# Cross attention with one shared key head: softmax taken in one pass, V·Wo made one layer ahead, and a new interleaving of two streams

### What is the reference?

```python
xn, cn = layer_norm(x, ln_g, ln_b), layer_norm(context, cln_g, cln_b)
q = (xn @ Wq).reshape(b, n, 16, 64).transpose(0, 2, 1, 3) * 64 ** -0.5
k, v = split(cn @ Wkv)                                # 64 context rows, 64 columns each
attn = softmax(einsum('bhid,bjd->bhij', q, k))
out = einsum('bhij,bjd->bhid', attn, v).transpose(0, 2, 1, 3).reshape(b, n, 1024) @ Wo
h, gate = split(xn @ Wff1)                            # 512 columns each
return out + silu(gate) * h @ Wff2
```

### What was edited?

The change makes the scores once, with queries on the partitions. VectorE finds the maximum, subtracts it, sums the exponentials and normalises them in units of 512 columns (four per stream); ScalarE takes the exponential in place. The normalised probabilities are transposed and multiplied by V·Wo (`vw`, 1,024 columns), which L1f now makes beside K·Wq and which is kept in the place of L0f's expert weights. For that reason a stream's first copy of `vw` waits until the other stream's L0f matmuls are done. L1f's copy of the transposed x in bank 2 waits for `vw`. The feed-forward pieces of L2x are placed between the attention pieces, on two banks, with the same `Silu` activation. The constant `sel2` and its load go. The strings of turns are new for every engine and for all layers.

```diff
 def norm_tensor(nc, pe, K, S, L):
     pe.wait_ge(S.V.sem, S.V.at(L, "xn"))
+    if L == "L1f":
+        pe.wait_ge(S.A.sem, S.A.at(L, "vw1"))
...
 def l1f_tensor(nc, pe, K, S, L, before):
-    nc.tensor.matmul(S.bank(2)[0:64, 0:64], S.cnT[:], wv, start=True, stop=True)
-    nc.tensor.matmul(S.bank(2)[64:128, 0:64], S.cnT[:], wv, start=True, stop=True).then_inc(T.sem, T.hit(L, "kv"))
+    nc.tensor.matmul(S.bank(2)[0:64, 0:64], wv, S.cnT[:], start=True, stop=True)
+    nc.tensor.matmul(S.bank(2)[64:128, 0:64], wv, S.cnT[:], start=True, stop=True).then_inc(T.sem, T.hit(L, "kv"))
...
+    nc.tensor.matmul(S.bank(2), S.vpair[:], K.w("L2x", "wo")[:, 0:512], start=True, stop=True)\
+        .then_inc(T.sem, T.hit(L, "vw0"))
+    yield
+    pe.wait_ge(A.sem, A.at(L, "vw0"))
+    nc.tensor.matmul(S.bank(0), S.vpair[:], K.w("L2x", "wo")[:, 512:1024], start=True, stop=True)\
+        .then_inc(T.sem, T.hit(L, "vw1"))
...
 def l1f_scalar(nc, act, K, S, L, before):
+    act.wait_ge(S.other.T.sem, S.other.T.at("L0f", "y"))
+    for n, bank in enumerate((2, 0)):
+        yield
+        act.wait_ge(T.sem, T.at(L, "vw%d" % n))
+        nc.scalar.activation(S.vw[:, n * 512:(n + 1) * 512], S.bank(bank), ACT.Copy).then_inc(A.sem, A.hit(L, "vw%d" % n))
...
 def l2x_tensor(nc, pe, K, S, L, before):
-    for t in range(TILES):
-        ins = nc.tensor.transpose(S.misc_bf[:, t * P:(t + 1) * P], S.nm2[:, t].rearrange("p j s -> p (j s)"),
-                                  K.ident_bf)
...
-            nc.tensor.matmul(out, S.kw[:, a * P:(a + 1) * P], S.xnT[:], start=True, stop=False)
-            ins = nc.tensor.matmul(out, K.sel2[:, a], S.nmT[:], start=False, stop=True)
...
-                ins = nc.tensor.matmul(S.bank(n)[:, (a - a0) * 130:(a - a0 + 1) * 130], S.ef[:, a * SEQ + t * P:][:, 0:P],
-                                       S.vpair[:], start=True, stop=True)
...
+        pe.wait_ge(V.sem, V.at(L, "p", u))
...
+        for a in range(4):
+            ins = nc.tensor.transpose(S.bank(2)[:, a * P:(a + 1) * P], S.e[:, u, a * P:(a + 1) * P], K.ident)
...
+            ins = nc.tensor.matmul(S.misc[:, t * P:(t + 1) * P], S.eT(u)[:, a * P:(a + 1) * P],
+                                   S.vw[:, (first + a) * P:(first + a + 1) * P], start=u % 2 == 0 and a == 0, stop=u == 3 and a == 3)
...
 def l2x_vector(nc, dve, link, K, S, L, before):
+        nc.vector.tensor_reduce(S.negm2[:, u], scores(u), X, ALU.max, negate=True).then_inc(V.sem, V.hit(L, "max", u))
...
+        nc.vector.tensor_tensor(wide(u), scores(u), S.negm2[:, u].unsqueeze(2).to_broadcast([P, 8, KEYS]), ALU.add)\
...
+        nc.vector.tensor_reduce(S.total[:, u], wide(u), X, ALU.add).then_inc(V.sem, V.hit(L, "sum", u))
...
+        nc.vector.reciprocal(S.total[:, u], S.total[:, u]).then_inc(V.sem, V.hit(L, "rec", u))
...
+        nc.vector.tensor_tensor(wide(u), wide(u), S.total[:, u].unsqueeze(2).to_broadcast([P, 8, KEYS]), ALU.mult)\
```

More of the change, by code:

```diff
@@ L948, in l0f_gpsimd, with add_output @@
     yield
-def add_output(nc, dve, S, L, y):
-    dve.wait_ge(S.T.sem, S.T.at(L, "y"))
+def add_output(nc, dve, S, L, y, *last):
+    dve.wait_ge(S.T.sem, S.T.at(L, *(last or ("y",))))
     nc.vector.tensor_tensor(S.x[:], y[:, 0:SEQ].rearrange("p (t d) -> p t d", d=P), S.x[:], ALU.add)\
         .then_inc(S.V.sem, S.V.hit(L, "x"))
-L1F_PLAN = dict(tensor=["up0", "up1", "y", "cT", "kv", "kw"], scalar=["r0", "r1", "cnT", "kc", "kwc"],
+L1F_PLAN = dict(tensor=["up0", "up1", "y", "cT", "kv", "kw", "vw0", "vw1"],
+                scalar=["r0", "r1", "cnT", "kc", "kwc", "vw0", "vw1"],
                 vector=["cvar", "xq", "cn", "h0", "h1", "x"], gpsimd=["crstd"])
@@ L1022, in l1f_scalar @@
         nc.scalar.activation(S.kpair[r, r], S.bank(1)[r, 0:KEYS], ACT.Copy)
-        ins = nc.scalar.activation(S.vpair[r, 65 * half:65 * half + 64], S.bank(2)[r, 0:64], ACT.Copy)
+        ins = nc.scalar.activation(S.vpair[r, r], S.bank(2)[r, 0:64], ACT.Copy)
     ins.then_inc(A.sem, A.hit(L, "kc"))
@@ L1071, in l1f_gpsimd @@
     yield
+UNITS = 4
 L2X_PLAN = dict(
     gpsimd=[],
[L1076 to L1081, removed]
+    vector=[("max", 0), ("max", 1), ("sub", 0), ("sub", 1), ("sum", 0), ("max", 2), ("rec", 0), ("sub", 2), ("p", 0),
+            ("sum", 1), ("max", 3), ("rec", 1), ("sub", 3), ("p", 1), ("sum", 2), ("h", 0), ("rec", 2), ("h", 1),
+            ("p", 2), ("h", 2), ("sum", 3), ("h", 3), ("rec", 3), ("p", 3), "x"],
+    scalar=[("e", 0), ("e", 1), ("e", 2), ("eT", 0), ("e", 3), ("eT", 1), ("g", 0), ("g", 1), ("g", 2), ("eT", 2),
+            ("g", 3), ("eT", 3)],
+    tensor=[("s", u) for u in range(UNITS)]
+    + [("ff", 0), ("turn", 0), ("ff", 1), ("o", 0), ("turn", 1), ("o", 1), ("ff", 2), ("turn", 2), ("ff", 3), ("o", 2),
+       ("turn", 3), ("o", 3)])
 def l2x_gpsimd(nc, pool, K, S, L, before):
@@ L1094, in l2x_tensor @@
     pe.wait_ge(A.sem, A.at(before, "xnT"))
-    for u in range(4):
+    for u in range(UNITS):
         t, first = u // 2, 4 * (u % 2)
-        if u == 3:
+        if u >= 2:
             yield
[L1099 to L1102, removed]
+            pe.wait_ge(V.sem, V.at(L, "sub", u - 2))
+        nc.tensor.matmul(S.bank(u % 2), S.xnT[:, t * P:(t + 1) * P], S.kw[:, first * P:(first + 4) * P],
+                         start=True, stop=True).then_inc(T.sem, T.hit(L, "s", u))
@@ L1124, in l2x_tensor @@
[L1124 to L1132, removed]
-                ins = nc.tensor.matmul(S.bank(n)[:, (a - a0) * 130:(a - a0 + 1) * 130], S.ef[:, a * SEQ + t * P:][:, 0:P],
-                                       S.vpair[:], start=True, stop=True)
[L1135 to L1150, removed]
+    def turn(u):
+        yield
+        pe.wait_ge(V.sem, V.at(L, "p", u))
+        if u:
+            pe.wait_ge(A.sem, A.at(L, "eT", u - 1))
+        for a in range(4):
+            ins = nc.tensor.transpose(S.bank(2)[:, a * P:(a + 1) * P], S.e[:, u, a * P:(a + 1) * P], K.ident)
+        ins.then_inc(T.sem, T.hit(L, "turn", u))
@@ L1151, in l2x_tensor, with ff, output @@
+    def ff(c):
+        yield
+        if c < 2:
+            pe.wait_ge(V.sem, V.at(L, "sub", c + 2))
+        else:
+            pe.wait_ge(V.sem, V.at(L, "h", c - 2))
+        for i in range(2):
+            ins = nc.tensor.matmul(S.bank(c % 2)[:, i * SEQ:(i + 1) * SEQ], W(L, "w1")[:, i * 512 + c * P:][:, 0:P],
                                    S.xnT[:], start=True, stop=True)
         ins.then_inc(T.sem, T.hit(L, "ff", c))
+    def output(u):
+        t, first = u // 2, 4 * (u % 2)
         yield
+        pe.wait_ge(A.sem, A.at(L, "eT", u))
+        for a in range(4):
+            ins = nc.tensor.matmul(S.misc[:, t * P:(t + 1) * P], S.eT(u)[:, a * P:(a + 1) * P],
+                                   S.vw[:, (first + a) * P:(first + a + 1) * P], start=u % 2 == 0 and a == 0, stop=u == 3 and a == 3)
+        ins.then_inc(T.sem, T.hit(L, "o", u))
@@ L1154, in l2x_tensor, with down @@
+    def down(t):
+        for c in range(4):
+            nc.tensor.matmul(S.misc[:, t * P:(t + 1) * P], S.ff(c)[:, t * P:(t + 1) * P],
+                             W(L, "w2")[:, c * P:(c + 1) * P], start=False, stop=t == 0 and c == 3)
+    yield from ff(0)
+    yield from turn(0)
+    yield from ff(1)
+    yield from output(0)
+    yield from turn(1)
+    yield from output(1)
+    yield from ff(2)
+    yield from turn(2)
+    yield from ff(3)
     yield
     pe.wait_ge(V.sem, V.at(L, "h", 3))
[L1156 to L1162, removed]
@@ L1163, in l2x_tensor, with exp @@
-    ins.then_inc(T.sem, T.hit(L, "y"))
+    down(0)
+    yield from output(2)
+    down(1)
+    yield from turn(3)
+    yield from output(3)
     yield
 def l2x_scalar(nc, act, K, S, L, before):
[L1169 to L1174, removed]
+    T, V, A = S.T, S.V, S.A
+    def exp(u):
         yield
-        act.wait_ge(T.sem, T.at(L, "s2", u))
-        nc.scalar.activation(S.e[:, u], S.bank(u % 3), ACT.Exp, scale=64.0 ** -0.5).then_inc(A.sem, A.hit(L, "e", u))
+        act.wait_ge(V.sem, V.at(L, "sub", u))
+        nc.scalar.activation(S.e[:, u], S.e[:, u], ACT.Exp, scale=64.0 ** -0.5).then_inc(A.sem, A.hit(L, "e", u))
@@ L1178, in l2x_scalar, with turned, silu @@
+    def turned(u):
         yield
[L1179 to L1184, removed]
+        act.wait_ge(T.sem, T.at(L, "turn", u))
+        if u >= 2:
+            act.wait_ge(T.sem, T.at(L, "o", u - 2))
+        nc.scalar.activation(S.eT(u), S.bank(2), ACT.Copy).then_inc(A.sem, A.hit(L, "eT", u))
+    def silu(c):
@@ L1185, in l2x_scalar @@
         yield
         act.wait_ge(T.sem, T.at(L, "ff", c))
-        nc.scalar.activation(S.scratch[:, c * SEQ:(c + 1) * SEQ], S.bank(c % 3)[:, SEQ:2 * SEQ], ACT.Silu)\
-            .then_inc(A.sem, A.hit(L, "g", c))
-        yield
+        nc.scalar.activation(S.ff(c), S.bank(c % 2)[:, SEQ:2 * SEQ], ACT.Silu).then_inc(A.sem, A.hit(L, "g", c))
+    yield from exp(0)
+    yield from exp(1)
+    yield from exp(2)
+    yield from turned(0)
+    yield from exp(3)
+    yield from turned(1)
+    yield from silu(0)
```

(103 more changed lines are left out.)

42 lines of the change are left out of this document (8 added, 34 removed).

### Where does the old version spend its time?

How to read it: one execution, slowest core, us unless ns; L and a number is a source line. 1 busy time by engine, 2 the same in 40 slices (tenths; PEclk the granted TensorE clock), 3 DMA queues, 4 the chain that set the end, 5 groups by cost and what they waited for, 6 DMA issues and landing times.

```text
span 446.6 us, 6723 instructions; the slowest of 8 cores (440.2 to 446.6 us)
## 1 busy us (share of the span) xinstructions
PE 358.8 (80%) x2646; PEld 245.0 (55%) x2646; DVE 231.9 (52%) x714; ACT 186.0 (42%) x444; POOL 23.5 (5%) x44
## 2 busy tenths in 40 slices
PE   1657867989887879585688989999998887969875
PEld 0435543364755447453155879999987433455453
DVE  6687547473545075667665242124375491156353
ACT  1322313333422433599841545557244535433310
POOL 3001000000000011000000000000000000000010
PEclk9999999899955555968589999999999976795555
DMA  7999347000000000000000000000000000000000
GB/s 193 269 344 305 104 145 233 2 0 1 1 0 2 0 1 1 0 1 2 0 0 1 0 1 1 1 1 1 1 1 0 1 1 0 2 1 1 0 1 23
DMA packets 4223, 18.42 MB, mean 41 GB/s; under 512 B 1376, under 2 KB 2400, under 8 KB 3808
## 3 DMA queue, kind: packets, MB, share of 16 engines
q1 hardware_dynamic: 4192, 18.00, 13.2%
HBM read 17.73 MB, written 0.26 MB: 40 GB/s over the span
## 4 chain that ended last, share of the span: by engine, by line
PE 63%; DVE 20%; ACT 8%; issue 4%; DMA 2%; POOL 1%; SPq 0%; POOLq 0%; DVEq 0%; ACTq 0%
PE ps L1268 7%; PE ps L1281 6%; PE ps L412 5%; PE ps L398 3%; PE ps L293 3%; PE ps L365 3%; DVE negm L503 2%; DMA x_sb<-in_x 2%; PE ps L255 2%; PE ps L784 2%; PE ps L256 2%; DVE negm L598 2%; PE ps L424 2%; PE ps L1150 2%; PE ps L1159 2%
## 5 line engine op out<-in xcount | busy, mean ns | idle before, releaser
L503 DVE TENSOR_REDUCE negm<-ps 128x2 f32<-128x512 f32 (+1 forms) x56 | 35.2, 686 | 6.3 <-PE ps L365 4.2
L151 POOL TENSOR_TENSOR rstd<-var,neg_half 128x2 f32<-128x2 f32 x24 | 16.8, 699 | 396.8 <-DVE var L136 360.0
L1309 ACT ACTIVATE scratch<-ps,weights_sb 128x256 f32<-128x256 f32 x64 | 26.0, 476 | 22.6 <-PE ps L1281 22.4
L1268 PE MATMUL ps<-weights_sb,scratch 128*128 128x128 f32 x256 | 33.4, 279 | 0.2 <-DVE x_sb L1345 0.2
L1268 PEld LDWEIGHTS ps<-weights_sb,scratch 128*128 128x128 f32 x256 | 31.7, 191 | 1.9 <-DVE x_sb L1345 0.7
L1281 PE MATMUL ps<-xnT,weights_sb 128*128 128x256 f32 x128 | 31.3, 385 | 0.0
L582 ACT ACTIVATE e<-ps,negm 128x256 f32<-128x256 f32 x64 | 29.4, 485 | 4.3 <-DVE negm L598 4.2
L398 PE MATMUL ps<-operands 32*64 32x256 f16 (+2 forms) x192 | 23.9, 350 | 8.8 <-ACT e L454 3.5
L160 PE MATMUL ps<-weights_sb,xn 128*128 128x128 f32 x48 | 13.2, 372 | 21.6 <-DVE xn L141 21.6
L174 ACT ACTIVATE xnT<-ps 128x256 f32<-128x256 f32 x22 | 8.3, 383 | 43.6 <-PE ps L160 43.3
L255 PE MATMUL ps<-scratch,heads 128*128 128x256 f16 (+1 forms) x96 | 21.5, 287 | 5.8 <-DVE scratch L328 5.2
(11 more groups left out here) (332 smaller groups left out, 750.4 us busy)
## 6 DMA issues: line engine op xcount, KB each, us to landing
weights_sb<-in_weights SPq DMA_DIRECT2D x1, 6536.0 KB, 27.9
weights_sb<-in_weights SPq DMA_DIRECT2D x1, 4116.0 KB, 16.1
weights_sb<-in_weights SPq DMA_DIRECT2D x1, 1890.0 KB, 33.9
weights_sb<-in_weights SPq DMA_DIRECT2D x6, 257.5 KB, 8.9
weights_sb<-in_raw SPq DMA_DIRECT2D x1, 706.0 KB, 7.7
weights_sb<-in_raw SPq DMA_DIRECT2D x1, 512.0 KB, 7.3
heads<-in_heads SPq DMA_DIRECT2D x1, 512.0 KB, 9.3
weights_sb<-in_weights SPq DMA_DIRECT2D x1, 402.0 KB, 4.4
```

Source lines behind the costliest of these rows:

```text
L503: nc.vector.tensor_reduce(out, scores, X, ALU.max, negate=True).then_inc(V.sem, V.hit(L, "max", u))
L1268: nc.tensor.matmul(out, S.scratch[:, (e % 2) * 1024 + c * SEQ + t * P:][:, 0:P], W(L, "w2")[:, (e * MOE_C + c) * P:][:, 0:P], start=c == 0 ...
L1309: ins = nc.scalar.activation(S.scratch[:, (e % 2) * 1024 + (2 * i + c) * SEQ:][:, 0:SEQ], S.bank(n % 3)[:, c * SEQ:(c + 1) * SEQ], ACT.Gel ...
```

### How long did it take before?

| what | value |
| --- | --- |
| median of 3 runs | 446.12 us (445.76 to 446.6) |
| the profiled execution, own time | 448.35 us |
| its span, slowest of 8 cores (core 3) | 446.6 us |
| PE busy | 358.8 us, 80% of the span |
| DVE busy | 231.9 us, 52% |
| ACT busy | 186.0 us, 42% |
| share of the chain of waits | PE 63%, DVE 20%, ACT 8% |

### What was expected?

TensorE was taken to bound the kernel where the change acts. From 446 us, 16 us of removed L2x matmuls went off and 4 us for V·Wo came on, turns at zero: 434 us, range 423 to 443 us.

### Did it help?

The edit saved 4.0% of the run time.

The changed kernel takes 428.61 us (median of 4 runs, 425.85 to 429.71), the kernel before 446.36 us beside it (446.12 us in its own three runs). The ratio is 0.9597, 95% interval 0.955 to 0.9645: 17.75 us faster. Every ratio here leaves out the executions in which the cores of one die ran at a lower granted clock than the others, and is formed with executions of the kernel before made beside it, so it isn't the quotient of the medians. The profiled execution took 425.85 us; its slowest core, core 1, has a span of 424.1 us.

The account below looks back on a forecast made before the run.

Parts of the forecast that it names:

- TensorE's work removed where TensorE is nearly full: In L2x, dropping second scores, maximum-adding matmul and V product frees TensorE, the bounding engine; 16 us gained.
- should hide: In L2x, the interleaved feed-forward was expected to hide much of the longer softmax chain; no size given.
- The price of the removed work, 21.5 us: TensorE time of L2x's second scores, maximum-adding matmul and V product, both streams: 9.0 + 4.4 + 8.1 us.
- Half of the leading stream's share (5.3 us): Stream 0's removed L2x matmuls lie beside stream 1's L2a, where VectorE gains passes; only half counted, 5.3 us.
- all of the following stream's (10.7 us): Stream 1's removed L2x matmuls lie where TensorE is 100% busy, so all 10.7 us count as gained.
- The total of 16 us: Gain from removed L2x TensorE work: 10.7 us for stream 1 plus 5.3 us for stream 0.
- 8.8 was reckoned for the new passes: VectorE in L2x gains two passes and more per unit, some 8.8 us over both streams, less the old normalisation.
- The picture of one stream in L2x beside the other in the expert layer: From about 246 to 340 us these run together, with TensorE 100% busy at the full clock.
- V·Wo was charged 4 us: In L1f, V·Wo adds four 512-column matmuls and four copies; partly covered by the other stream, cost 4 us.
- Zero for the turns, with a spread of 6 us: New turns shift waits in every layer; unpriced, so taken as zero with a spread of some 6 us.
- Half clock as the way to a slower kernel: In L2x, streams wait on VectorE softmax passes, TensorE drops to half clock, time near 451 us; slower had chance 0.10.

### Why was the prediction right, and where it was wrong?

The prediction was 434 us in a range of 423 to 443, faster at 0.87. The time was 428.61 us against 446.36, so the direction and the range held, and the gain of 17.75 us was under-sized at 12. The mechanism, TensorE's work removed where TensorE is nearly full, was right as far as it went; a condition for it was missing, and most terms of the sum were off.

**The main cause** is TensorE's removed work in L2x, in a stretch that TensorE fills: the second set of scores, the matmul that adds the maxima, and the product with V. Put back into the changed kernel with their results unused, these matmuls raised the time from 428.6 to 445.8 us; the ratio to the kernel before went from 0.9597 to 0.9951. The stretch from the leading stream's end of L2a to the following stream's end of L2f grew by 14.6 us, and TensorE's busy time in it by 15.1 us. Of the 20.3 us that this stretch lost, 3.1 us more is idle time of TensorE that went away, and most of the rest, about 2 us, is work that the new turns moved behind its end: 23 matmul records of the leading stream's next attention, which L3 holds in addition (578 against 555). With the old turns from the leading stream's end of L2f on, L3 has 555 again and the stretch takes 115.0 us in place of 112.1.

**The condition that was taken for granted.** The prediction treated the removed work as time in itself, and only added in one sentence that the interleaved feed-forward "should hide" the longer softmax chain. In the kernel before, with its old turns and old chain of steps, taking the same matmuls out brought nothing: ratio 1.0002 (0.9954 to 1.005). TensorE then stood idle 2.9 us at a time behind a norm, where the second scores had stood, and the clock fell from 1.00 to 0.50 over the next 10 us. In a variant of this with all values kept finite the stretch took 132.1 us against 132.4 us. The reverse holds too: the new order with the old amount of TensorE work has a ratio of 0.9951. So the gain needs both: less work, and a new order that lets what is left close up. It wasn't tested which part of the new order does this (one pass in place of two, the feed-forward between the units, or the new turns), since none of them was run alone in L2x.

**The price of the removed work, 21.5 us, was too high.** It was the sum of three busy rows (9.0 + 4.4 + 8.1 us). Records of alternating matmuls overlap, and each row counts the overlap as its own. From start to start one round of scores and maxima takes 0.54 us and eight records of the V product 0.90 us: 16 x 0.54 + 8 x 0.90 = 15.8 us.

**Half of the leading stream's share (5.3 us) and all of the following stream's (10.7 us).** The total of 16 us came out close to the 14.6 us measured by luck, since two errors cancel: the price was too high, and a quarter of it was struck off. The leading stream's matmuls, put back alone, made the stretch 6.7 us longer, and so the following stream's made up the remaining 7.9 us. There was hardly any slack to halve: from 220 to 240 us TensorE is busy 18.5 of 20 us after the change. In the whole kernel VectorE's busy time grew by 5.4 us, where 8.8 was reckoned for the new passes. The picture of one stream in L2x beside the other in the expert layer held for the kernel before, where TensorE was busy 92.3 of the 94.0 us from 246 to 340 us (98%, not the 100% read from a part of it). It doesn't hold after the change: the following stream ends L2x at 256.9 us, 6 us behind the leading one and 34 us ahead of the end of the leading stream's experts.

**V·Wo was charged 4 us and cost nothing.** Left out, it let the following stream leave L2a at 225.8 us, against 225.7 us with it. From the leading stream's end of L1f to the following one's end of L2a it took 59.7 us without and 59.8 us with it. Its four copies are 2.4 us of ScalarE and its matmuls 4.1 us of TensorE, in a part where the rest covers them.

**Zero for the turns, with a spread of 6 us.** In the changed kernel the leading and the following stream leave L2a 3.1 and 5.1 us sooner. With the old computation and the new turns up to L2a, the streams were 5.8 and 14.2 us ahead at the end of L1f, but only 1.1 and 2.3 us at the end of L2a, and the whole kernel was no faster (ratio 1.0065, 1.0024 to 1.0106). A lead ahead of L2a is mostly given back in it. The spread was right; the 3 us that arrive in the changed kernel are in the measured 17.75 us and weren't in the sum.

**Half clock as the way to a slower kernel.** It was a real one: together with idle time (16.3 us in place of 9.1) it is what ate the gain when the work alone was taken out of the old order. In the changed kernel it didn't come to that; the clock of the stretch went from 0.96 to 0.94.

In sum: 3.1 us from ahead of the stretch and 20.3 us in it, less 2.5 us in L3, is 20.9 us between the two profiled executions, by the median of the cores. The medians of all runs differ by 17.75 us; the profiled execution of the changed kernel was the fastest of its four, 425.85 us.

### What carries over to other kernels?

Price removed matmuls from start to start in a timeline of the place, not by adding busy rows of groups that alternate. Ahead of taking work from an engine that looks full, look at what stands next in its fixed order: if that waits for another engine, the removed work was a filler, and its hole costs idle time and then the clock. An experiment in each direction, the work put back into the new kernel and taken out of the old one, tells whether the work or the order brings the gain; here neither did alone.

### What did the runs show of the hardware?

- 2.88 us without a matmul, with 1.6 us busy in 5 us around it, was followed by a granted clock of 0.52 and 0.50 over the next two stretches of 5 us; one layer later the same (5.0 us with 2.1 us busy, then 0.59 and 0.73). 4.3 us of extra matmuls in the first hole left the stretch as long as it was (132.3 against 132.1 us).
- The records of a 256-column float32 matmul with 0.60 us for its pair and a bfloat16 one with 0.27 us follow each other every 0.54 us, at a granted clock of 1.00.
- L3's 578 matmuls took 98.9 to 103.4 us with the same instructions, at a clock of 0.71 and 0.65. Differences of 3 us between single profiles of this kernel can be the clock alone.
